# Scatters two at a time, softmax sums by a column of ones, and the first routed rows turned among the projections

**Trace summary.** The page is one execution under the profiler, slowest core; times in us unless marked ns, Lnnn a source line. Parts: engine busy times, 40 slices in busy tenths (PEclk is TensorE's granted clock), DMA queues, the critical chain, the costliest instruction groups (busy, mean ns, idle before and its releaser), DMA issues.

```text
span 1396.6 us, 20699 instructions
## 1 busy us (share of the span) xinstructions
PE 1299.5 (93%) x6233; PEld 1053.9 (75%) x6233; DVE 776.3 (56%) x1365; ACT 686.6 (49%) x1243; POOL 695.6 (50%) x600
## 2 busy tenths in 40 slices
PE   5993399799999999999999799999999999999997
PEld 4782288788888888888887577777778777777776
DVE  6450013522222222222222599989989899999986
ACT  6420013322222222222222587777777777878775
POOL 5137730399406000510000467878877778888663
PEclk9996699999999999999999899999999999999999
DMA  8136520156424211321111423332333332323012
GB/s 275 43 112 239 205 83 31 40 186 191 125 59 139 67 61 61 114 87 56 61 61 47 142 59 62 74 61 55 62 73 59 77 75 46 77 36 75 16 46 92
DMA packets 82169, 123.35 MB, mean 88 GB/s; under 512 B 20177, under 2 KB 28497, under 8 KB 82065
## 3 DMA queue, kind: packets, MB, share of 16 engines
q1 hardware_dynamic: 51216, 60.62, 15.0%
q0 software_dynamic: 11312, 27.23, 8.8%
q10 hardware_dynamic: 19536, 34.17, 7.5%
HBM read 74.41 MB, written 39.05 MB: 81 GB/s over the span
## 4 chain that ended last, share of the span: by engine, by line
PE 72%; POOL 13%; issue 5%; DMA 3%; SPq 2%; DVE 2%; ACT 2%; POOLq 0%; ACTq 0%; DVEq 0%
PE bank L48 66%; DMA rot_sin<-sum_b 3%; POOL sum_b L594 2%; PE bank L1462 2%; POOL rot_sin L557 2%; POOL sum_b L597 2%; POOL rot L562 2%; PE bank L1402 2%; POOL store_b L606 2%; SPq L416 1%; POOL sum_b L599 1%; POOL sum_a_split L604 1%; PE bank L1576 1%; ACT sum_b L799 1%; SPq L417 1%
## 5 line engine op out<-in xcount | busy, mean ns | idle before, releaser
L48 PE MATMUL bank<-store_b,store_a 128*128 128x512 f32 (+1 forms) x1536 | 321.0, 361 | 6.0 <-DVE store_b L1292 3.1
L48 PE MATMUL bank<-slots,x_turned 128*128 x1296 | 321.1, 397 | 5.0 <-POOL slots L527 4.9
L48 PEld LDWEIGHTS bank<-store_b,store_a 128*128 128x128 f32 x1536 | 259.9, 191 | 62.9 <-issue 10.7
L48 PEld LDWEIGHTS bank<-slots,x_turned 128*128 128x128 f32 x1296 | 241.3, 190 | 55.1 <-issue 6.7
L957 DVE TENSOR_TENSOR hid_t<-bank,hid_t 128x512 fp32r<-128x512 f32 x70 | 48.4, 691 | 366.0 <-ACT hid_t L664 338.0
L48 PE MATMUL bank<-slots,hid_t 128*128 (+1 forms) x840 | 211.1, 400 | 24.8 <-issue 23.0
L48 PEld LDWEIGHTS bank<-slots,hid_t 128*128 128x128 f32 x840 | 155.2, 190 | 56.7 <-issue 25.4
L48 PE MATMUL bank<-store_b 128*128 128x512 f32 x768 | 190.4, 396 | 5.8 <-ACT bank L847 4.6
L48 PEld LDWEIGHTS bank<-store_b 128*128 128x128 f32 x768 | 139.7, 188 | 51.2 <-issue 24.2
L525 POOL CAST slots<-staging 128x512 f32 (+1 forms) x84 | 51.3, 611 | 187.7 <-PE bank L48 184.7
L1292 DVE TENSOR_TENSOR store_b<-p_store,store_b 128x512 fp32r<-128x512 f32 x128 | 136.3, 1066 | 4.7 <-ACT store_b L834 1.3
(11 more groups left out here) (209 smaller groups left out, 1928.0 us busy)
## 6 DMA issues: line engine op xcount, KB each, us to landing
staging<-in_w SPq DMA_DIRECT2D x56, 256.0 KB
sorted_y<-y_store ACTq DMA_DIRECT2D x54, 256.0 KB
rows<-sorted_x ACTq DMA_DIRECT2D x51, 260.0 KB
rot_sin<-sum_b SPq DMA_DIRECT2D x128, 64.0 KB, 2.1
staging<-in_wg SPq DMA_DIRECT2D x28, 256.0 KB
shared_y<-y_store ACTq DMA_DIRECT2D x16, 256.0 KB
raw<-in_wot SPq DMA_DIRECT2D x16, 256.0 KB, 2.9
acc<-in_x SPq DMA_DIRECT2D x16, 256.0 KB, 5.4
```

Of the source, the lines that this page charges most:

```text
L48: made = pe.matmul(out, a, b, start=first and n == 0, stop=last and n == len(pairs) - 1, skip_group_check=onto)
```

**Old kernel.**

| | us |
|---|---|
| median of 3 runs (1398.16 to 1403.07) | 1399.07 |
| the profiled execution | 1398.43 |
| its span | 1396.6 |
| TensorE busy (share of the span) | 1299.5 (93%) |
| VectorE busy | 776.3 (56%) |
| GpSimd busy | 695.6 (50%) |
| ScalarE busy | 686.6 (49%) |

**Reference program.**

```python
# attention: 16 heads of 128, rotary part of 64, latent of 128
c_Q = x @ W_DQ.T ;  c_KV = x @ W_DKV.T
q = concat(c_Q @ W_UQ.T, rope(c_Q @ W_QR.T))
k = concat(c_KV @ W_UK.T, rope(x @ W_KR.T))       # rotary key shared by the heads
scores = where(causal, clip(q @ k.T, -80, 80), -inf)
out = softmax(scores / sqrt(192)) @ (c_KV @ W_UV.T) @ W_O.T
# mixture: one shared expert, 7 routed ones, the best 3 of each token
p = softmax(x @ gate_w + gate_b) ; top 3 of p + biases, their p divided by its sum
y = ffn(x, shared) + sum_e ffn(x, W1[e], Wg[e], W2[e]) * w_e
```

**Patch.** Scatters alternate between two semaphores, and each waits for the second last before it; the padding DMAs come after them under the same rule. The sums come from eight float32 products with a column of ones as the moving side and the exponentials (or GpSimd's partial sums of them) as weights, so they land as columns in PSUM, and VectorE inverts them there; the rounding of the partial sums, their remainders, the copy of the two rows and its DMAs go. The inversion moves to the start of the next unit. The first two routed row blocks are transposed during and after the projections, into banks 0 and 3, and some gate arithmetic is moved to earlier blocks. Two register loads use another call.

```diff
 # GpSimd
-            pool.wait_ge(on["padding_made"], 1)
-            for e in range(NE):
-                pool.indirect_dma_start(sorted_x, ...padding[:, e:e + 1]..., rows_a[:, NA, :], None).then_inc(on["padded"], 16)
...
             for t in range(NT):
                 for j in range(TOP_K):
+                    n = TOP_K * t + j
+                    if n >= 2:
+                        pool.wait_ge(on[f"scattered{n % 2}"], 16 * (n // 2))
                     pool.indirect_dma_start(sorted_x, bass.IndirectOffsetOnAxis(ap=place[:, t, j:j + 1], axis=0),
-                                            row_of(t), None).then_inc(on["scattered"], 16)
+                                            row_of(t), None).then_inc(on[f"scattered{n % 2}"], 16)
+            pool.wait_ge(on["padding_made"], 1)
+            for e in range(NE):
+                if e < 2:
+                    pool.wait_ge(on[f"scattered{e}"], 16 * TOP_K * NT // 2)
+                else:
+                    pool.wait_ge(on[f"padded{e % 2}"], 16 * (e // 2))
+                pool.indirect_dma_start(sorted_x, ...padding[:, e:e + 1]..., rows_a[:, NA, :], None).then_inc(on[f"padded{e % 2}"], 16)
...
-                pool.wait_ge(on["sums_high"], 2 * u + 1)
-                pool.tensor_tensor(sum_a_lo, sum_a[:], sum_a_hi.bitcast(F32), ALU.subtract)
-                pool.wait_ge(on["sums_high"], 2 * u + 2)
-                pool.tensor_tensor(sum_b_lo, sum_b[:], sum_b_hi.bitcast(F32), ALU.subtract).then_inc(on["sums_low"], 1)
 # ScalarE: sum_a_hi, sum_b_hi and divisor_rows are no longer made; SyncE: sum_store is no longer loaded
 # VectorE
             def invert(u):
+                sums = ring.bank("sums", u)[:, 0:8].rearrange("p (n h t) -> p n h t", n=2, h=2)
+                dve.wait_ge(on["dens_done"], u + 1)
+                dve.reciprocal(inv_store[:, u % 2], sums).then_inc(on["inverted"], 1)
 # TensorE, projections
-                turn(NT - 1)
+                    if t == NT - 2:
+                        turn_block(0)
...
                 up(b)
+                if b == NT:
+                    turn(NT - 1)
+                    turn_block(1)
 # TensorE, attend
-                pe.wait_ge(on["sums_low"], u + 1)
-                product(pe, row[:, :, 0:P], [(unit_r[:, 0, :], v) for v in first], last=False)
-                product(pe, row[:, :, P:2 * P], [(unit_r[:, 0, :], sum_a_hi), (unit_r[:, 0, :], sum_a_lo)], ...)
-                product(pe, row, [(unit_r[:, 1, :], sum_b_hi), (unit_r[:, 1, :], sum_b_lo)], first=False).then_inc(on["dens_done"], 1)
+                first = prob(u, 0).rearrange("p (h t) -> p h t", h=2)
+                for tt in range(TB):
+                    if tt:
+                        pe.wait_ge(on["sum_step"], 4 * u + (1, 4, 4)[tt - 1])
+                    for h in range(2):
+                        w = (first[:, h, 0:P], sum_a[:, h, :], sum_b[:, h, 0:P], sum_b[:, h, P:2 * P])[tt]
+                        n = 4 * (tt // 2) + 2 * h + tt % 2
+                        made = pe.matmul(ring.bank("sums", u)[:, n:n + 1], w, one[:, 0:1], start=True, stop=True)
+                made.then_inc(on["dens_done"], 1)
```

More of the change, by code:

```diff
@@ L216, in program @@
         v_slots = [carve(2 * 2 * D).rearrange("p (h s d) -> p h s d", h=2, s=2) for _ in range(2)]
-        sum_b_hi = carve(2 * H2).rearrange("p (h t) -> p h t", h=2)
-        sum_b_lo = carve(2 * H2).rearrange("p (h t) -> p h t", h=2)
         ctx = whole.enter_context(ExitStack())
@@ L222, in program @@
         raw_wr = tile(ctx, "raw_wr", [P, P])
-        unit = tile(ctx, "unit", [P, 2, 2])
-        unit_r = tile(ctx, "unit_r", [P, 2, 2], F32R)
-        sum_store = tile(ctx, "sum_store", [P, 2, 2, 2, 2])
+        one = tile(ctx, "one", [P, 8])
         inv_store = tile(ctx, "inv_store", [P, 2, 2, 2, 2])
         ratio = tile(ctx, "ratio", [P, 2, 2, 2])
-        tile(ctx, "staging_rest", [P, NS * D - 2 * (3 * P + D) - P - 48])
+        tile(ctx, "staging_rest", [P, NS * D - 2 * (3 * P + D) - P - 32])
         p_store = tile(ctx, "p_store", [P, NG + 1, BANK])
[L230 to L233, removed]
         sum_a = tile(ctx, "sum_a", [P, 2, P])
-        tile(ctx, "y_store_rest", [P, 2 * D - 6 * P])
+        tile(ctx, "y_store_rest", [P, 2 * D - 2 * P])
         cap = tile(ctx, "cap", [P, 2 * P])
@@ L242, in program @@
         moe = tile(ctx, "moe", [P, NM, D], side="right")
-        sems(*(f"x_in{n}" for n in range(NT)), "scattered", *(f"staged{n}" for n in range(NS)), *(f"row_in{n}" for n in range(3)),
-             *(f"y_sent{n}" for n in range(2)), "gate_in", "consts_in", "zeros_in", "padded",
+        sems(*(f"x_in{n}" for n in range(NT)), "scattered0", "scattered1", "padded0", "padded1", *(f"staged{n}" for n in range(NS)), *(f"row_in{n}" for n in range(3)),
+             *(f"y_sent{n}" for n in range(2)), "gate_in", "consts_in", "zeros_in",
              "cat_in", *(f"x_back{b}" for b in range(NB)), *(f"base_in{n}" for n in range(NM)), *(f"part_in{n}" for n in range(NM)),
              "rope_in", "angles_in", "raw_in0", "raw_in1", "wr_in",
-             *(f"divisor_sent{s}{n}" for s in range(2) for n in range(2)), "rot_swapped0", "rot_swapped1", "out_sent")
+             "rot_swapped0", "rot_swapped1", "out_sent")
         sems("ident_zeroed", "ident_made", "half_made", "warm", "shift_made", "pad_made", "zero_made", "cleared",
@@ L255, in program @@
              "scale_step", "scale_made", "y_done", "y_evicted", "cat_high", "cat_low", "moe_added")
-        sems("k_zeroed", "cap_filled", "cap_made", "unit_zeroed", "unit_made", "unit_rounded", "proj_done", "ckv_high", "proj_taken", "kr_done",
+        sems("k_zeroed", "cap_filled", "cap_made", "one_made", "proj_done", "ckv_high", "proj_taken", "kr_done",
              "lat_turned", "lat_high", "lat_low", "head_done", "head_high", "head_low", "wr_high", "wr_low",
@@ L259, in program @@
              "q_done", "q_high", "q_low", "scores_done", "exps_done", "clipped", "p_high", "p_low0", "p_low",
-             "sum_step", "sums_high", "sums_low", "o_done", "o_high", "o_low", "dens_done", "rows_made", "inverted",
+             "sum_step", "o_done", "o_high", "o_low", "dens_done", "inverted",
              "ratio_made", "part_done", "rescaled", "out_done", "out_added")
@@ L268, in turn_bank @@
         def turn_bank(n):
-            return banks[4 + n % 2]
+            return banks[{NT: 0, NT + 1: 3}.get(n, 4 + n % 2)]
         def staging_free(eng, n):
@@ L331, in ring_bank_free @@
             elif kind == "sums":
-                pe.wait_ge(on["rows_made"], n[0] + 1)
+                pe.wait_ge(on["ratio_made"], n[0] + 1)
         def prob_slot_free(act, u, g):
@@ L383, in sync_program @@
                     if n == CH + NS - 1:
-                        sp.wait_ge(on["scattered"], 16 * TOP_K * NT)
-                        sp.wait_ge(on["padded"], 16 * NE)
+                        for n in range(2):
+                            sp.wait_ge(on[f"scattered{n}"], 16 * TOP_K * NT // 2)
+                            sp.wait_ge(on[f"padded{n}"], 16 * ((NE + 1 - n) // 2))
                         for r in range(3):
@@ L450, in sync_program @@
                     head_weights(p + 1, 1)
[L451 to L457, removed]
             for tt in range(TB):
@@ L501, in pool_program @@
             pool.wait_ge(on["zeros_in"], 16 * NE)
-            pool.wait_ge(on["padding_made"], 1)
-            for e in range(NE):
-                pool.indirect_dma_start(sorted_x, bass.IndirectOffsetOnAxis(ap=padding[:, e:e + 1], axis=0),
-                                        rows_a[:, NA, :], None).then_inc(on["padded"], 16)
             pool.wait_ge(on["share_made"], 1)
@@ L513, in pool_program @@
                 for j in range(TOP_K):
+                    n = TOP_K * t + j
+                    if n >= 2:
+                        pool.wait_ge(on[f"scattered{n % 2}"], 16 * (n // 2))
                     pool.indirect_dma_start(sorted_x, bass.IndirectOffsetOnAxis(ap=place[:, t, j:j + 1], axis=0),
-                                            row_of(t), None).then_inc(on["scattered"], 16)
+                                            row_of(t), None).then_inc(on[f"scattered{n % 2}"], 16)
[5 more added lines that the diff above has]
+                    pool.wait_ge(on[f"padded{e % 2}"], 16 * (e // 2))
+                pool.indirect_dma_start(sorted_x, bass.IndirectOffsetOnAxis(ap=padding[:, e:e + 1], axis=0),
+                                        rows_a[:, NA, :], None).then_inc(on[f"padded{e % 2}"], 16)
             pool.wait_ge(on["tables_made"], 1)
-            pool.wait_ge(on["scattered"], 16 * TOP_K * NT)
+            for n in range(2):
+                pool.wait_ge(on[f"scattered{n}"], 16 * TOP_K * NT // 2)
             def split_job(o, k, hi, lo):
@@ L535, in pool_program @@
             for o in range(1, NE):
-                need = nc.values_load(job_tab[0:1, 1, o:o + 1], engines=POOL_ONLY, min_val=NT, max_val=NBK,
```

(89 more changed lines are left out.)

**Predicted.** TensorE was taken to set the pace from the shared experts to the end, busy 93% of the span. 1399 us - 47 (scatter stall) - 3 (first rows) + 2 (attention) = 1351 us, range 1328 to 1395.

**Effect.** New time over old: 0.9676, so faster.

The changed kernel takes 1354.41 us (median of 4 runs, 1353.97 to 1354.74), against 1398.78 us for the kernel before on the same chip. The ratio is 0.9676, interval 0.9657 to 0.9696: 44 us less.

A forecast was written before the change was run, and what follows sets the result against it.

The forecast's parts named there:

- 2 us lost in attention: Attention: new sums cost 12 us more over 32 units, the 8.7 us remainder wait goes, some rescale waits shrink; up 2 us.
- The forecast's main step: Scatter stretch: TensorE's 25.3 and 21.4 us gaps without releaser, about 47 us, mostly go with two scatters in flight; 40 us.
- The forecast's own objection: Scatters: 2.75 us to land over 1.26 us between issues says little more than two were in flight already, so the stall may stay.
- The reason given for the stall: Scatter stretch: instructions reach TensorE, ScalarE and VectorE late while the scatters' transfers fill the queues; about 47 us.
- The slower scatters stay covered: 48 scatters take 67 us, start some 9 us earlier, end near where they did; shared blocks, projections, 23 us splitting cover them.
- the halving of 2.75 us: Scatters: one takes 2.75 us from issue to landing, so two in flight give a period of about 1.4 us, against 1.26.
- The rival time of 1435 us: Whole kernel: stall stays and a one-column pass costs 0.15 us, 47 us more less 9; chance of slower 0.12.
- The first rows: Projections: turning the first routed rows among them adds perhaps 3 us of gain.

**Why the prediction was right, and where a step was wrong.**

The forecast was 1351 us: 47 us won in the stretch of the scatters, 3 us among the projections and 2 us lost in attention. Measured: 1354.4 us, with 50.3 and 2.1 us won, 0.6 us lost in attention, and 7.6 us lost in the routed blocks, for which the forecast had no term. That the sum came so near is in part luck: the 7.6 us are half covered by the 3.3 us won beyond the 47, and two errors in attention cancel.

**The main cause: the scatters no longer follow each other back to back.** Issued on GpSimd one per 1.26 us, the scatters bring TensorE, VectorE and ScalarE almost to a stand. With the waits before the scatters taken out of the changed kernel, it took 1406.2 us instead of 1354.4; with the waits put into the kernel before, and of the rest of the change only the register loads, that took 1365.4 us instead of 1397.8. With a fill on GpSimd in place of the waits, one scatter per 1.51 us and no wait for any landing, the changed kernel took 1356.6 us. Whether it is the interval that counts or the number in flight is not told apart: at 2.75 us from issue to landing, 1.26 us means 2.2 in flight and 1.51 us 1.8, by estimate. The forecast's main step (TensorE's gaps of 25.3 and 21.4 us, for which the profile names no releaser, are the cost, and the waits remove them) held, and its term was near: 47 us in the sum (40 in the text), 50.3 us measured up to the first projection. A small part of this is TensorE's granted clock, which fell from full speed (2.4 GHz) to half of it (1.2 GHz) while the engine stood: its mean was 0.63 of full speed from 108 to 171.9 us before, and full speed from 108 to 211 us after. Before, twelve matmuls at 167.60 us took 4.52 us, and twelve at 174.70 us, at full speed again, 2.88. The forecast's own objection, that little more than two were in flight already, was right as a number (2.2), and yet the small step down to two sufficed. The forecast had no reason for that, so this too was in part luck.

**The reason given for the stall was wrong in one half.** The forecast read it as instructions that arrive late because the transfers fill the queues. The first half fits, but is not shown: the matmuls of one product, which wait for nothing between them, came singly, mostly 2.1 to 2.8 us apart. The second half falls as far as bytes and a long queue go: with half the bytes per row and no waits the kernel took 1407.6 us, at 113 GB/s instead of 211, and with a limit of four in flight, which held back one scatter of 48, it took 1400.5 us. Which resource a close train of indirect writes takes from the other engines stays open; the number of rows per scatter was not varied. Nor does the interval explain the end of the stall: without the waits the last scatter was issued at 148.06 us and the padding followed 1.8 us apart, yet TensorE and VectorE did nothing until 165.4; the changed kernel issues its padding at nearly the same pace beside a TensorE that is busy for all of it. The Trainium skill's "SBUF — State Buffer", section "SBUF: two separate sides", says that a DMA's data side and the engines' ports are apart and do not slow each other. As far as data goes the runs agree: TensorE was busy for 38.00 of 38.00 us beside a paced train of 208 GB/s. To conclude from it that a train of DMAs can't stop an engine would be a mistake here.

**The slower scatters stay covered, with less to spare than forecast.** Forecast: 1.4 us apart, ending where they did. Measured: 1.67 us apart, and the weight splitting, which waits for them, begins at 179.65 us instead of 162.70. It lasts some 24 us, and the first routed block begins at 217.6 us, so 14 us are left and nothing waits for it. The step that failed is the halving of 2.75 us: a pair of scatters takes mostly 3.0 us, some pairs 3.2 to 5.9. The Trainium skill's "DMA: Bandwidth & Descriptors", section "Anatomy of one DMA — SWDGE (gpsimd) path", gives about 2.0 us plus the bytes over 436 GB/s for such a DMA, by which the 266,240 bytes of a scatter (128 rows of 520 values of 4 bytes) take an estimated 2.6 us; the 2.75 us of the trace agree.

**The rival time of 1435 us was too high.** It had two conditions: that the stall stays, and that a product's pass of one column costs 0.15 us, for 47 us more. The first was made by taking the waits out: 1406.2 us. The second did not hold: 0.107 us.

**Attention was right in sum by luck, its terms were not.** Forecast: 0.08 us for a pass of one column, an estimate from longer passes, so that the new sums cost 12 us more over 32 units, against 8.7 us of waits and some more. Measured: 1.71 us for 16 passes, 0.107 us each, so 0.78 us more per unit, 25 us over 32 units. The trace of before had the price: two float32 passes of 128 columns each start there at 1042.47 and 1042.58 us, 0.11 us apart, so that one column saves nothing. Two things pay for it. TensorE's idle time in attention falls from 26.5 to 13.2 us (length of the stretch less busy time, by windows), 13.3 us: the wait for the remainders of the sums that GpSimd made, 8.7 us, and that for ScalarE's scaling of the output by the inverted sums, 4.6 us, are both gone. And the 24 output products of a unit, which wait for that scaling, no longer come with small gaps: they are busy 179.4 us instead of 190.4 in all. The two lines of the windows over attention, before and after (length; busy us and instructions of TensorE, its weight loads, VectorE, ScalarE and GpSimd; granted clock, share of the DMA engines, GB/s):

```profile
765.10:1396.60 631.50, 605.03 (x2863) 479.37 (x2861) 553.67 (x760) 481.44 (x844) 461.66 (x336) 0.99 0.30 66
```

```profile
720.30:1352.40 632.10, 618.94 (x3183) 520.28 (x3181) 509.70 (x760) 415.59 (x747) 394.16 (x272) 0.99 0.30 66
```

TensorE bounds this stretch, so what ScalarE (66 us less busy) and GpSimd (68 us less) save there is worth no more than that: attention took 632.1 us instead of 631.5.

**A term was left out: the register load.** The forecast passed over the two register loads that use another call; one of them is made on TensorE in each routed block. The routed blocks took 502.7 us instead of 495.1, and from one to the next it is 9.26 us instead of 9.10 (medians), 0.16 us at the head of the block. With the second load of each block made by that call too, it is 9.55 us, and the kernel took 1370.5 us, 16.1 us more. The old call was not put back in the changed kernel. But the kernel before, with only the waits and the register loads changed, also has 9.26 us, and the waits are over before the routed blocks begin. So the call is what makes a block longer. The 7.6 us of the whole stretch also hold waits for weights (2.3 us before, 3.9 after) and, in the kernel before, some 7 us at the low clock.

**The first rows.** Turning them among the projections was to give 3 us; that stretch is 2.1 us shorter.

**What to carry to other kernels.**

Where all engines show long gaps without a releaser at once, look for what one engine issues back to back in that stretch: here a train of 48 indirect DMAs at 1.26 us each cost some 50 us on engines that took no part in them. Spacing them to 1.5 or 1.7 us cost next to nothing, since what waits for them still ended before it was needed, with 14 us to spare in the changed kernel. Test such a reading by changing the spacing, the bytes and the number in flight apart from each other; the last was not done here. And price the small lines of a diff by how often they run: one register load in each of 54 blocks gave back a sixth of the gain.

**What the runs showed of the hardware.**

- A step of some 0.25 us decides whether the stall starts: at 1.26 us between indirect writes TensorE was busy for 10.88 of 38 us, at 1.51 us for all 38. The stall is no proportional loss.
- It starts late and ends late: in the kernel before TensorE was still busy for all of 90.7 to 108 us of a train that began at 90.67 us. With the waits taken out, the last scatter was issued at 148.06 us, and TensorE and VectorE did nothing until 165.4, beside padding writes 1.8 us apart.
- The stall depends neither on the bytes (113 or 211 GB/s) nor on whether GpSimd waits for landings.
- A float32 product of one column takes two passes of 0.107 us. The 16 weight loads of 128 x 128 run through the whole of it (810.04 to 811.91 us), so that they set the time is likely, not shown. The same sums with two columns of weights and 256 to 512 moving columns took 0.93 us for six passes, 0.155 us each.
- A register load by the other call lengthened a routed block by 0.16 us, and a second one behind it by 0.29 us more (medians of 9.10, 9.26 and 9.55 us).
